# Five source tiles a visit of the last layer take their second kind's value from SBUF instead of TensorE

### What is the reference?

```python
kidx = jnp.clip(edges, 0, nb - 1)
e = S1[rows[:, None], kidx] + S2[rows[None, :], kidx]
e = jnp.where(valid, jax.nn.leaky_relu(e, negative_slope=0.2), 0.0)
attn = jax.nn.softmax(e, axis=1)
out = jnp.einsum('ijh,jhd->ihd', attn, V.reshape(n, h, d)).reshape(n, h * d)
return out @ Pw + Pb
```

### Which lines change?

For source tiles 2, 7, 12, 24 and 28 of a visit, and for the second head of the pair, kind 1's value no longer passes through TensorE and PSUM. Two rows of target factors (a ratio and a factor, each 1024 long) are broadcast over 128 partitions into SBUF from DRAM once a visit. ScalarE takes relu(ratio * j1 - j0) and then adds j0, which is the maximum; GpSimd multiplies by the factor; VectorE copies from SBUF. ScalarE does its two operations just ahead of the rectify of five steps earlier. The last visit has the three of these tiles up to tile 12. The sums of four visits share the room of the new buffers, so three are stored to DRAM and loaded back before the projection. The stage before the layer makes the factors and stores the rows.

```diff
+DIRECT_TILES = (2, 7, 12, 24, 28)
+DIRECT_AHEAD = 5
+DIRECT_ROWS_AT = 30
+LAST_DIRECT_ROW = 12
...
 (stage before the layer, ScalarE)
+            nc.scalar.activation(i_direct[:, :, 0, :], yz[:, 0, :, H + 1:2 * H:2], ACT.Exp,
+                                 scale=1.0 - SLOPE1).then_inc(direct_made, 1)
+            nc.scalar.activation(i_direct[:, :, 1, :], logs[:, :, 0, 1:H:2], ACT.Exp, scale=SLOPE1).then_inc(direct_made, 1)
+            nc.scalar.activation(g.j_direct[:, :, 0:2, :], logs[:, :, 1:4:2, 1:H:2], ACT.Exp).then_inc(direct_made, 1)
...
 (last layer)
+        DIRECT = [2 * (v * NT + jt) + 1 for v in range(len(visits)) for jt in DIRECT_TILES
+                  if v < LAST or jt <= LAST_DIRECT_ROW]
...
+                def load_direct(v):
+                    q, b = visits[v]
+                    if v >= 1:
+                        sp.wait_ge(direct_done, PER_VISIT * v)
+                    for side in range(2):
+                        src = g.direct_dram[b // 2, b % 2 * IT0:(b % 2 + 1) * IT0, side, q, :].unsqueeze(0)
+                        sp.dma_start((direct_ratio, direct_factor)[side].rearrange("p (t i) -> p t i", i=P),
+                                     src.to_broadcast([P, IT0, P])).then_inc(direct_in, 16)
+
+                load_direct(0)
                 load_rows(sp, g, 1)
...
                     sp.wait_ge(selected, 2 * (n - CODE_TILES) + 2)
                     load_codes(sp, g, n)
...
+                    if jt == DIRECT_ROWS_AT and v + 1 < len(visits):
+                        load_direct(v + 1)
+                    if jt == STORE_AT and v - 1 in MOVED[:-1]:
+                        sp.wait_ge(scaled, v)
+                        sp.dma_start(sums_at(v - 1), sums_in_layer(g, v - 1)).then_inc(sums_stored, 16)
...
 (GpSimd)
+                    if not by_matmul(s):
+                        pool.wait_ge(direct_begun, 2 * DIRECT.index(s) + 2)
+                        nc.gpsimd.tensor_tensor(direct_value, direct_value, direct_factor,
+                                                ALU.mult).then_inc(direct_done, 1)
...
 (ScalarE)
+                def begin_direct(d):
+                    n, e, v, jt, q, b = place(d)
+                    k = DIRECT.index(d)
+                    if k >= 1:
+                        act.wait_ge(selected, DIRECT[k - 1] + 1)
+                    act.wait_ge(direct_in, 32 * (v + 1))
+                    nc.scalar.activation(direct_value, direct_ratio, ACT.Relu, bias=g.j_direct[:, jt, 2, q:q + 1],
+                                         scale=g.j_direct[:, jt, 1, q:q + 1]).then_inc(direct_begun, 1)
+                    act.wait_ge(direct_begun, 2 * k + 1)
+                    nc.scalar.activation(direct_value, direct_value, ACT.Identity,
+                                         bias=g.j_direct[:, jt, 0, q:q + 1]).then_inc(direct_begun, 1)
...
                 for s in range(STEPS1):
                     n, e, v, jt, q, b = place(s)
-                    act.wait_ge(filled, s + 1)
-                    half = slot[s % SLOTS1].rearrange("p c k -> p (c k)")
-                    nc.scalar.activation(half, half, ACT.Relu, scale=-1.0).then_inc(rectified, 1)
+                    if s + DIRECT_AHEAD in DIRECT:
+                        begin_direct(s + DIRECT_AHEAD)
+                    if by_matmul(s):
+                        act.wait_ge(filled, number(s) + 1)
+                        half = slot[s % SLOTS1].rearrange("p c k -> p (c k)")
+                        nc.scalar.activation(half, half, ACT.Relu, scale=-1.0).then_inc(rectified, 1)
...
 (VectorE)
-                    dve.wait_ge(topped, s + 1)
+                    if by_matmul(s):
+                        dve.wait_ge(topped, number(s) + 1)
+                        other = slot[s % SLOTS1].rearrange("p c k -> p (c k)")
+                    else:
+                        dve.wait_ge(direct_done, DIRECT.index(s) + 1)
+                        other = direct_value
...
 (TensorE)
-                    if s + 1 < STEPS1:
+                    if s + 1 < STEPS1 and by_matmul(s + 1):
                         differences(s + 1)
-                    if s < STEPS1:
+                    if s < STEPS1 and by_matmul(s):
                         add_back(s)
```

More of the change, by code:

```diff
@@ L86 @@
 TABLE_ITEMS = 4 * QUADS
+DIRECT_TILES = (2, 7, 12, 24, 28)
+DIRECT_AHEAD = 5
+DIRECT_ROWS_AT = 30
+LAST_DIRECT_ROW = 12
+KEPT = 6
+MOVED = (6, 7, 8, 9)
+STORE_AT = 24
 TABLES_FROM = 32
@@ L114, in gat_program @@
     g.r0_dram = dram("r0_rows", (2, NT // 2, H, P), F32)
+    g.direct_dram = dram("direct_rows", (2, NT // 2, 2, QUADS, P), F32)
     g.den_dram = dram("den_rows1", (QUADS * NBM, 2, IBM), F32)
@@ L143, in gat_program @@
         g.w_f = sb("w_f", [P, NT, H], F32)
+        g.j_direct = sb("j_direct", [P, NT, 3, QUADS], F32)
         g.last_sums = g.x1_one[:, 0:IBM]
@@ L183, in gat_program @@
             general = general_buffers(g, middle)
-        g.early_sums = sb("sums_all", [P, EARLY - 1, IBM], F32)
+        g.early_sums = sb("sums_all", [P, KEPT, IBM], F32)
+        g.direct = sb("direct", [P, len(MOVED), IBM], F32)
         layer1(nc, g, general)
@@ L673, in between @@
     r0_turned, r0_copied = sem("r0_turned"), sem("r0_copied")
+    direct_made = sem("direct_made")
     pieces_cut, pieces_turned, pieces_copied = sem("pieces_cut"), sem("pieces_turned"), sem("pieces_copied")
@@ L740, in between @@
         reach = g.sb("reach", [P, 4], F32, local)
+        i_direct = g.sb("i_direct", [P, NT, 2, QUADS], F32, local)
+        direct_t = g.sb("direct_t", [P, 2, P], F32, local)
         ps_all = local.enter_context(nc.psum_tensor("mid_ps", [P, 8, BANK], F32))
@@ L834, in _ @@
             load_rows(sp, g, 0)
+            sp.wait_ge(r0_copied, 2)
+            sp.dma_start(g.direct_dram.rearrange("m t s q i -> (t s q) m i"), direct_t[:]).then_inc(g.rows_stored, 16)
+            sp.wait_ge(g.rows_stored, 32)
         @block.vector
@@ L1088, in _ @@
             last.then_inc(wide_ready, 1)
+            nc.scalar.activation(i_direct[:, :, 0, :], yz[:, 0, :, H + 1:2 * H:2], ACT.Exp,
+                                 scale=1.0 - SLOPE1).then_inc(direct_made, 1)
+            nc.scalar.activation(i_direct[:, :, 1, :], logs[:, :, 0, 1:H:2], ACT.Exp, scale=SLOPE1).then_inc(direct_made, 1)
+            nc.scalar.activation(g.j_direct[:, :, 0:2, :], logs[:, :, 1:4:2, 1:H:2], ACT.Exp).then_inc(direct_made, 1)
+            act.wait_ge(direct_made, 3)
+            nc.scalar.activation(g.j_direct[:, :, 2, :], g.j_direct[:, :, 0, :], ACT.Copy, scale=-1.0)
             for n in (0, 1, 4):
@@ L1091, in _ @@
                 copy(table_part(n), table_bank(n)).then_inc(tables_by_act, 1)
+            act.wait_ge(r0_turned, 2)
+            copy(direct_t[:].rearrange("p m i -> p (m i)"), ps[PB][:, 2 * P:4 * P]).then_inc(r0_copied, 1)
             for n in range(1, PB, 2):
@@ L1190, in _ @@
                 last.then_inc(tables_turned, 1)
+            pe.wait_ge(direct_made, 2)
+            pe.wait_ge(r0_copied, 1)
+            direct_flat = i_direct[:].rearrange("p t s q -> p (t s q)")
+            for m in range(2):
+                last = nc.tensor.transpose(ps[PB][:, (2 + m) * P:(3 + m) * P], direct_flat[:, m * P:(m + 1) * P], g.ident[:])
+            last.then_inc(r0_turned, 1)
             pe.wait_ge(pieces_cut, 1)
@@ L1210, in program @@
                 pe.wait_ge(tables_by_dve, 3)
-                pe.wait_ge(r0_copied, 1)
+                pe.wait_ge(r0_copied, 2)
                 for n, (odd, first, m) in enumerate(score_groups(wide)):
@@ L1262, in sums_of_visit @@
         return g.last_sums
-    if v < EARLY - 1:
+    if v < KEPT:
         return g.early_sums[:, v, :]
+    if v in MOVED:
+        return g.direct[:, v - KEPT, :]
     if v == EARLY - 1:
@@ L1268, in sums_of_visit, with sums_in_layer @@
     return late[:, (v - EARLY) * IBM:(v - EARLY + 1) * IBM]
+def sums_in_layer(g, v):
+    return g.direct[:, len(MOVED) - 1, :] if v in MOVED else sums_of_visit(g, v)
 def layer1(nc, g, general):
@@ L1275, in layer1 @@
     rows_loaded = [sem(f"rows_loaded{h}") for h in range(HG)]
-    factors_loaded = sem("factors_loaded")
+    factors_loaded = direct_in = sem("factors_or_direct_in")
     kind_set = sem("kind_set")
@@ L1279, in layer1 @@
     mask_ready = sem("mask_ready")
-    w_ready = sem("w_ready")
     t_ready = sem("t1_ready")
     pairs_done = sem("pairs_done")
-    weighed = sem("weighed")
+    w_ready = direct_begun = sem("w_ready_or_direct_begun")
+    weighed = direct_done = sem("weighed_or_direct_done")
     sums_stored = g.sums_stored
-    r_stored, c_stored = sem("r_stored"), sem("c_stored")
+    r_stored = den_stored = sem("r_or_den_stored")
+    c_stored = rec_stored = sem("c_or_rec_stored")
     rows, factors, t1, mask, kind = general.rows, general.factors, general.t1, general.mask, general.kind
@@ L1293, in layer1 @@
     selected, multiplied, acc_read = sem("selected"), sem("multiplied1"), sem("acc_read")
```

(37 more changed lines are left out.)

### Where does the old version spend its time?

The page is one execution under the profiler, slowest core; times in us unless marked ns, Lnnn a source line. Parts: engine busy times, 40 slices in busy tenths (PEclk is TensorE's granted clock), DMA queues, the critical chain, the costliest instruction groups (busy, mean ns, idle before and its releaser), DMA issues. The chain is left out here.

```text
span 1860.1 us, 28208 instructions
## 1 busy us (share of the span) xinstructions
PE 1773.0 (95%) x10751; PEld 536.6 (29%) x10751; DVE 1660.4 (89%) x1316; ACT 1378.8 (74%) x1452; POOL 1390.1 (75%) x1209
## 2 busy tenths in 40 slices
PE   4999998589999999999999999999999999999997
PEld 2334435422222222222222222222222222222222
DVE  5999996599999999999999999999999999999995
ACT  4999994367777777777777777777777777777774
POOL 3777873377787878787888878787878787878782
PEclk8999999589999999999999999999999999999999
DMA  9999962032433121322221221222222212121111
GB/s 314 317 328 331 330 212 63 28 80 63 93 74 78 52 80 50 77 51 77 54 76 58 71 66 60 66 64 69 61 69 60 69 59 71 58 72 57 49 55 23
DMA packets 176481, 185.32 MB, mean 100 GB/s; under 512 B 24618, under 2 KB 141162, under 8 KB 175880
## 3 DMA queue, kind: packets, MB, share of 16 engines
q1 hardware_dynamic: 156664, 165.42, 30.4%
q10 hardware_dynamic: 19680, 18.10, 2.9%
HBM read 163.69 MB, written 19.78 MB: 99 GB/s over the span
## 5 line engine op out<-in xcount | busy, mean ns | idle before, releaser
L1630 DVE COPY_PREDICATED t_tile<-tables,l_ps 128x1024 f32<-128x1024 int8 x1024 | 1340.8, 1311 | 111.2 <-PE l_ps L1685 17.1
L1481 POOL TENSOR_SCALAR t_tile<-tables,tau_f 128x1024 f32<-128x1024 f32 x1024 | 1132.7, 1118 | 300.9 <-PE l_ps L1699 287.8
L1557 ACT ACTIVATE l_ps<-l_ps 128x1024 f32<-128x1024 f32 x1024 | 1032.4, 1008 | 366.4 <-PE l_ps L1675 342.7
L1699 PE MATMUL l_ps<-t_tile,front 128*64 128x512 f32 x4096 | 1105.3, 618 | 0.0
L1675 PE MATMUL l_ps<-tables 12*128 12x512 bf16 x2048 | 398.3, 386 | 11.0 <-issue 7.2
L1685 PE MATMUL l_ps<-tables 6*128 6x512 bf16 x2048 | 397.8, 385 | 4.1 <-ACT l_ps L1557 3.2
L1675 PEld LDWEIGHTS l_ps<-tables 12*128 12x128 bf16 x2048 | 96.5, 91 | 840.3 <-issue 570.1
L1699 PEld LDWEIGHTS l_ps<-t_tile,front 128*64 128x64 f32 x4096 | 202.9, 135 | 233.6 <-issue 231.8
L445 POOL TENSOR_SCALAR t<-r_bc,tau 128x1024 f32<-128x1024 f32 x128 | 197.6, 1560 | 59.8 <-PE u_ps L596 58.2
L471 DVE SCALAR_TENSOR_TENSOR t<-tp,t 128x1024 f32<-128x1024 bf16 x128 | 149.3, 1218 | 20.4 <-ACT x_one L498 19.2
L583 PE MATMUL u_ps<-t,tables 128*64 128x512 f32 x512 | 124.7, 608 | 14.7 <-DVE t L471 14.7
(11 more groups left out here) (196 smaller groups left out, 338.1 us busy)
## 6 DMA issues: line engine op xcount, KB each, us to landing
tables<-in_adj SPq DMA_DIRECT2D x32, 2048.0 KB, 10.5
tables<-codes_t SPq DMA_DIRECT2D x512, 128.0 KB, 2.3
codes_t<-x_one ACTq DMA_DIRECT2D x64, 256.0 KB, 7.3
tables<-r_rows SPq DMA_DIRECT2D x32, 512.0 KB, 10.2
front<-rec_rows SPq DMA_DIRECT2D x30, 256.0 KB, 4.0
tables<-j_rows SPq DMA_DIRECT2D x4, 288.0 KB
xT_sb<-in_xT ACTq DMA_DIRECT2D x2, 512.0 KB, 6.3
out_nodes<-o SPq DMA_DIRECT2D x4, 256.0 KB, 2.6
```

Source lines behind the costliest of these rows:

```text
L1481: nc.gpsimd.tensor_scalar(t_tile[:, n % T_TILES, e, :], r0_rows[:, v % 2, e, :], NEVER, g.tau_f[:, jt, h:h + 1], ALU.min, ALU.max).then_in ...
L1557: nc.scalar.activation(half, half, ACT.Relu, scale=-1.0).then_inc(rectified, 1)
L1630: nc.vector.copy_predicated(t_tile[:, n % T_TILES, e, :], code_tile[:, n % CODE_TILES, :], slot[s % SLOTS1].rearrange("p c k -> p (c k)")) ...
L1699: last = nc.tensor.matmul(acc[e * F:(e + 1) * F, c, :], xw_pair[:, q % 2, jt, e, :], t_tile[:, n % T_TILES, e, c * BANK:(c + 1) * BANK], s ...
```

### How fast was the old version?

| | |
|---|---|
| time, median of 3 (lowest, highest) | 1865.17 us (1862.88, 1865.33) |
| the profiled execution: its time, its span | 1861.9 us, 1860.1 us |
| TensorE busy | 1773.0 us (95%) |
| VectorE busy | 1660.4 us (89%) |
| ScalarE busy | 1378.8 us (74%) |
| GpSimd busy | 1390.1 us (75%) |
| mean granted TensorE clock | 0.979 |
| rectify on ScalarE, 1024 times | 1008 ns each |
| VectorE's predicated copy, 1024 times | 1311 ns each |
| GpSimd's kind 0 value, 1024 times | 1118 ns each |
| stretch 600 to 1000 us: TensorE, VectorE, ScalarE, GpSimd busy | 398.66, 369.23, 305.45, 321.83 us |

### What happened to the run time?

The kernel now needs 23.4% more time.

The changed kernel takes 2302.19 us (median of four, 2292.32 to 2306.34) against 1865.25 us in the runs of the kernel before beside it: a ratio of 1.2336, 95% interval 1.2295 to 1.2378, so about 437 us more. The profiled execution has a span of 2290.5 us against 1860.1 us.

The account below looks back on a forecast made before the run. It took a loop between TensorE and ScalarE, about 1.41 us a step, as the bound. Kernel before, stalls, gain, row waits and first wait: 1865 + 125 - 16 + 187 + 10 = 2171 us, taken as 2165 us, between 2085 and 2225.

Parts of the forecast that it names:

- the two waits: TensorE stalled by ScalarE's two added operations, 125 us over 78 steps; and stalled for the broadcast rows, 187 us over 15 visits.
- The failed step: Lower TensorE clock after a standstill: about 1 us after each of 15 row waits, no term for the 78 stalls.
- The start of the layer: The first visit waits for its target rows too, some 10 us.
- What bounds it is a loop between TensorE and ScalarE: Last layer, a step of about 1.41 us: differences, rectify, add_back; ScalarE's 0.42 us idle has no slack behind it.
- Not an engine's sum of work: Last layer: no single engine's total work sets the step of about 1.41 us.
- The operations: ScalarE's two added operations ahead of a rectify, about 2.05 us together by the rectify's 1.01 us for the same shape.
- The stall: ScalarE's two operations less 0.42 us idle: 1.6 us, 78 times, 125 us.
- The gain of a bypassed step: Differences and add_back removed from 78 steps: at most 0.39 us each, taken as 0.2 us, 16 us in all.
- The wait for the rows: At a visit's end, single-buffered rows issued about a microsecond before use: about 11.5 us of stall, 15 times.
- about 1 us for a TensorE that comes back at a lower clock: Added to each row wait of about 11.5 us, making 12.5 us, 15 times.
- VectorE's and GpSimd's parts: Bypassed steps: GpSimd's product is hidden behind its run-ahead; no term for VectorE's copy.
- the rows' term: Row wait plus lower clock at visit ends: 12.5 us, 15 times, 187 us.

### Why was the prediction wrong?

The kernel before took 1865 us and the changed one 2302 us; forecast were 2165 us, at most 2225 us. The direction and the mechanisms of the two waits were right. The failed step is TensorE's clock behind ScalarE's delays: behind the 78 short stalls it was put at nothing, without a reason, and it measured 104 us.

The main cause of the measured outcome is that ScalarE's work for a bypassed step lies in a loop that has little room for it, so that TensorE stands still. It does so in two ways, and pays a third time by its clock. Between the spans (1860.1 and 2290.5 us) 430 us are shared out by the first and last start of the rectify, in this order in the kernel before, in the changed one, with the target rows loaded once, and with the rows loaded once and the standstills filled by matmuls of full height:

```profile
L1557 ACT ACTIVATE l_ps<-l_ps x1024: 1004/1008/1023, 371.9 to 1827.3; 128x1024 f32<-128x1024 f32 x171
L1650 ACT ACTIVATE l_ps<-l_ps x946: 969/1008/1027, 387.1 to 2257.7; 128x1024 f32<-128x1024 f32 x190
L1648 ACT ACTIVATE l_ps<-l_ps x946: 968/1008/1025, 386.9 to 2084.3; 128x1024 f32<-128x1024 f32 x190
L1648 ACT ACTIVATE l_ps<-l_ps x946: 968/1008/1025, 387.2 to 1979.0; 128x1024 f32<-128x1024 f32 x190
```

- The wait for the target rows at a visit's end: 173 us, of which 156.4 us is ScalarE waiting. With the rows loaded once the last layer took 1697.4 us instead of 1870.6 us, and the kernel 2116 us instead of 2302 us (186 us between the medians).
- The stalls by ScalarE's two operations, with the clock kept up: 136 us, 1.75 us for each of 78. That is the layer's 1591.8 us in the run with the standstills filled, less 1455.4 us before.
- The lower clock behind these stalls: 106 us, 1697.4 less 1591.8 us. As times of whole kernels it is 2116 less 2012 us, 104 us.
- The start of the layer: 15 us (first rectify at 387.1 instead of 371.9 us), against 10 us forecast. 12.7 us of it are also there without ScalarE's operations (384.6 us), so they belong to the first load of the rows.

Point by point:

- "What bounds it is a loop between TensorE and ScalarE" held for what it was used for: ScalarE was busy only 74%, and yet of the 2.38 us of its work for a bypassed step 1.80 us came out as delay of the next add_back (a step of 3.23 us instead of 1.43 us), since TensorE issues only one step's differences ahead. With ScalarE's two operations left out and the rows loaded once, the kernel took 1915 us; with them, 2116 us. "Not an engine's sum of work" goes too far. In the kernel before, TensorE goes from add_back (1002.93) over multiply (1003.25) to the next differences (1004.26) in 1.33 us, and only the remaining 0.07 to 0.10 us of a step is left for waiting on the rectify.
- The operations were put at 2.05 us a pair and took 2.38 us (1.23 and 1.15 us), since they were priced by the rectify's 1.01 us, which reads and writes PSUM; these read and write SBUF and take a scale and a bias per partition (the first) or a bias alone (the second). The stall was put at 1.6 us less 0.2 us gained, 109 us for 78, and measured 136 us. The Trainium skill, ScalarE: Activation LUTs, Step-by-step: what each stage is for, says that ScalarE is faster with PSUM than with SBUF as its destination; the sign agrees with these rows, but no run here separates the destination from the source or the operands.
- The gain of a bypassed step was put at 0.2 us, and none can be seen. In the changed kernel TensorE takes 1.33 us from differences to differences where add_back is missing (1054.70 to 1056.03), and as much in many complete steps beside it (1.34 us between the add_backs at 1041.71 and 1043.05). In the run without ScalarE's work and with the rows loaded once, six steps that include a bypassed one took 8.53 us in the median at full clock, against 8.47 us for six steps of the kernel before. Differences and add_back of neighbouring steps already ran beside each other.
- The wait for the rows was put at 11.5 us a visit from transfers of the same form, and measured 10.4 us (156.4 us in 15 waits); at one visit's end the rows were issued at 1077.04 and first used at 1089.44, 12.4 us later. With the lower clock behind it the term was put at 187 us and measured 173 us (186 us between the medians). That it came out so near is partly luck, as the wait was put too long and the clock behind it, 1 us, too short. With the waits kept and ScalarE's operations left out the kernel took 2072 us, and its layer was 40 us longer than before beyond the waiting itself: 2.7 us for each of the 15 waits.
- The failed step is the clock: "about 1 us for a TensorE that comes back at a lower clock", and only for the long waits. The clock also fell behind 50 of the 78 short standstills of 1.9 us once the rows were loaded only once, and TensorE then worked for microseconds at 1.2 GHz, where a step takes 2.19 to 2.45 us instead of 1.41 us. Filling the standstills with matmuls of full height shows what that costs: same ScalarE work, delayed steps as long, clock 1.00 instead of 0.92 in the layer, 104 us less. Putting the same two operations ahead of two rectifies instead of one shows it from the other side: two shorter standstills, clock 0.98, 125 us less, of which about 42 us are shorter stalls and the rest the clock. The Trainium skill, TensorE: Matmul & The Clock Gate, A second HAM failure mode: psum-queue depth-cycling, tells of a kernel that idles briefly between groups of matmuls so often that the clock swings between its two levels and throughput falls. The trace agrees: 0.5 and 1.0 alternate, and the layer of the changed kernel has about 450 us at the lower level.
- VectorE's and GpSimd's parts were put at nothing, and in the changed kernel this is bounded only: the copy from SBUF took 2.0 us instead of 1.31 us, 78 times, but VectorE had idle time (513 us before its copies). In the run without ScalarE's work all that the bypass costs in the layer is 36.5 us, and five copies of 6.5 to 6.9 us with the clock behind them can account for nearly all of that.

What stays open: whether narrow matmuls cannot hold the clock up at all, or could not here because 0.66 us of the gap was left (the kernel with them took 2137 us and its clock was 0.91). How the 17 us of the rows' term beyond the waiting divide was not measured by itself; that they are less than 15 times 2.7 us may be because the first stall of a visit and its lower clock are there without the wait too.

### What carries over to other kernels?

Idle time of an engine is not room for work: what counts is the slack of the loop it sits in. Here ScalarE was idle 26% of the time, and of 2.38 us of added work about 0.6 us found room. Where the matmul engine must wait, price the clock behind the wait as well as the wait, even for standstills of 2 us: 78 of them cost 136 us, and the clock another 104 us. Work that must go into such a loop belongs in small pieces (two pieces instead of one gave back 125 us). A row that the next stage needs at its first step has to be issued more than its landing time ahead, here some 12 us and not under 1 us, for which it needs a second buffer; no run here tried that, only loading the rows once (186 us less).

### What did the runs show of the hardware?

- The granted clock fell behind a standstill of 1.9 us (1.52 us of it idle by the trace) between two stretches of dense matmuls, behind 50 of 78 of them with the rows loaded once, and stayed at 0.5 for about 3.5 us in the stretch shown (1048 to 1051.5). Filling 1.46 us of the standstill with float32 matmuls of 128 rows left 0.23 us idle and kept the clock at 1.00 through the layer; filling 1.25 us of it with bf16 matmuls of 12 rows left 0.66 us idle and did not (0.91).
- VectorE's predicated copy took 1311 ns with its data in PSUM and 2.0 us in the median with its data in SBUF, 1281 ns at the least; and while GpSimd ran six operations of its own back to back over 6.58 us, one copy took 6.92 us and ended 1.14 us after the last of them. The Trainium skill, SBUF — State Buffer, Who interferes with whom, says that a VectorE instruction with two inputs in SBUF contends with a GpSimd instruction that reads SBUF, and that the later one is blocked. The trace agrees in kind: mask and data are both in SBUF here. It also shows that the block can last over several GpSimd instructions.
